# Attention keys and values as three products of split fp32r halves

### Which function is being tuned?

```
# x: 16 batches of 256 rows of 256; context: 16 x 120 x 256; all float32
score = einsum('nqh,hk,nlk->nql', layernorm(x), W_a, context)   # masked to a window
align = softmax(score) * gauss
ctx   = einsum('nql,nlh->nqh', align, context)
x     = x + tanh(concat([ctx, layernorm(x)]) @ W_c.T)
x     = x + ffn(layernorm(x))        # 8 experts of width 512, the two best of each row
```

### What was edited?

Keys are computed for two batches at once, in every second step (240 columns). Context, the centred `W_a` and the value half of `W_c` are split into a high half (rounded to fp32r) and the rest, and each product becomes three fp32r products. ScalarE rounds and VectorE subtracts: the weights once at the start, the context of two batches a step ahead, in every second step. `W_c` is loaded in two halves, and the second batch of context is loaded ahead of the positions and lengths. Values move to another PSUM bank, which the routing's row numbers share, and waits for that are added.

```diff
# SyncE
             load_cx(0)
+            load_cx(1)
             sp.dma_start(cond[:, :], ...
             sp.dma_start(leni[:, :], ...
# ScalarE
+            def context_high(k):
+                for b in (2 * k, 2 * k + 1):
+                    act.wait_ge(s_cx[b % CR], landed_cx(b))
+                if k >= 2:
+                    act.wait_ge(s_v, 2 * k - 2)
+                act.activation(cxh[:, k % 2, :, :, :], cx_raw[:, 2 * k % CR:2 * k % CR + 2, :, :],
+                               ACT.Copy).then_inc(s_cxh, 1)
...
+                if s == -1:
+                    act.wait_ge(s_wac, 2)
+                    for c in range(DC):
+                        act.activation(wah[:, c, :], wa_raw[:, c, :], ACT.Identity,
+                                       bias=wsum[:, c:c + 1]).then_inc(s_wah, 1)
+                    context_high(0)
+                if here(a) and a % 2 == 0 and a + 2 < NB:
+                    context_high(a // 2 + 1)
...
-                    act.wait_ge(s_k, after(n))
-                    act.wait_ge(s_s, room(n, 1))
-                    act.activation(kn[:, :, :], psK, ACT.Copy, scale=-1.0).then_inc(s_kn, 1)
+                    if n % 2 == 0:
+                        act.wait_ge(s_k, n // 2 + 1)
+                        act.wait_ge(s_s, n)
+                        act.activation(kn[:, :, :], psK, ACT.Copy, scale=-1.0).then_inc(s_kn, 1)
...
+                if s == -1:
+                    act.wait_ge(s_wv, 16)
+                    act.activation(wvh[:, :, :], wv_raw[:, :, :], ACT.Copy).then_inc(s_wvh, 1)
# VectorE
-            dve.tensor_tensor(wa[:, :, :], wa[:, :, :], wsum[:, :].unsqueeze(2).to_broadcast([P, DC, D]),
-                              ALU.add).then_inc(s_wac, 1)
+            dve.wait_ge(s_wah, DC)
+            for c in range(DC):
+                dve.scalar_tensor_tensor(out=wal[:, c, :], in0=wa_raw[:, c, :], scalar=wsum[:, c:c + 1],
+                                         in1=wah[:, c, :].bitcast(F32), op0=ALU.add,
+                                         op1=ALU.subtract).then_inc(s_wal, 1)
+
+            def context_low(k):
+                dve.wait_ge(s_cxh, after(k))
+                two = slice(2 * k % CR, 2 * k % CR + 2)
+                dve.tensor_tensor(cx[:, two, :, :], cx_raw[:, two, :, :], cxh[:, k % 2, :, :, :].bitcast(F32),
+                                  ALU.subtract).then_inc(s_cxl, 1)
+
+            context_low(0)
...  # behind en:
+                if here(a) and a % 2 == 0 and a + 2 < NB:
+                    context_low(a // 2 + 1)
...
                     masks()
                     outside(0)
+                    dve.wait_ge(s_wvh, 1)
+                    dve.tensor_tensor(wvl[:, :, :], wv_raw[:, :, :], wvh[:, :, :].bitcast(F32),
+                                      ALU.subtract).then_inc(s_wvl, 1)
                     dve.wait_ge(s_mean, 2)
# TensorE
-                    for m in range(DC):
-                        for c in range(DC):
-                            mm = pe.matmul(psK[:, m, :], wa[:, c, m * P:(m + 1) * P], cx[:, n % CR, c, :],
-                                           start=c == 0, stop=c == DC - 1)
-                    mm.then_inc(s_k, 1)
+                    if n % 2 == 0:
+                        keys(n // 2)
...
-                    for c in range(DC):
-                        mm = pe.matmul(psV[0:L, :], cx[:, n % CR, c, :], wc[:, c, :], start=c == 0, stop=c == DC - 1)
-                    mm.then_inc(s_v, 1)
+                    values(n)
...
+            def keys(k):
+                pe.wait_ge(s_cxh, after(k))
+                pe.wait_ge(s_kn, k)
+                now = 2 * k % CR
+                for m in range(DC):
+                    i = 0
+                    for wpart, xpart in ((0, 0), (0, 1), (1, 0)):
+                        if m == 0 and xpart == 1:
+                            pe.wait_ge(s_cxl, after(k))
+                        if k == 0 and m == 0 and wpart == 1:
+                            pe.wait_ge(s_wal, DC)
+                        for c in range(DC):
+                            two = cxh[:, k % 2, :, c, :] if xpart == 0 else cx[:, now:now + 2, c, :]
+                            mm = pe.matmul(psK[:, m, :], (wah, wal)[wpart][:, c, m * P:(m + 1) * P], two,
+                                           start=i == 0, stop=i == 3 * DC - 1)
+                            i += 1
+                mm.then_inc(s_k, 1)
+
+            def values(n):
+                pe.wait_ge(s_wvl, 1)
+                pe.wait_ge(s_vg, n)
+                if n >= 5:
+                    pe.wait_ge(s_q8, (n - 3) // 2)
+                i = 0
+                for xpart, wpart in ((0, 0), (0, 1), (1, 0)):
+                    for c in range(DC):
+                        one = cxh[:, n // 2 % 2, n % 2, c, :] if xpart == 0 else cx[:, n % CR, c, :]
+                        mm = pe.matmul(psV[0:L, :], one, (wvh, wvl)[wpart][:, c, :], start=i == 0, stop=i == 3 * DC - 1)
+                        i += 1
+                mm.then_inc(s_v, 1)
```

### What does the profiler show before the change?

The page is one execution under the profiler, slowest core; times in us unless marked ns, Lnnn a source line. Parts: engine busy times, 40 slices in busy tenths (PEclk is TensorE's granted clock), DMA queues, the critical chain, the costliest instruction groups (busy, mean ns, idle before and its releaser), DMA issues.

```text
span 466.4 us, 11091 instructions
## 1 busy us (share of the span) xinstructions
PE 450.3 (97%) x3500; PEld 432.4 (93%) x3500; DVE 345.9 (74%) x922; ACT 280.6 (60%) x529; POOL 213.5 (46%) x184
## 2 busy tenths in 40 slices
PE   5999999999999998999999999999999999999994
PEld 5898999999899998999999999999999999998883
DVE  5898787778888888676777677677767767766871
ACT  2556556556676656665666666566666656666771
POOL 3122676678657486524333422432342244255842
PEclk9999999999999999999999999999999999999998
DMA  7786778986343485523523442353244234223413
GB/s 237 251 278 168 277 251 290 311 292 202 107 138 103 69 246 130 103 48 50 91 39 58 74 68 48 51 88 51 48 72 71 48 51 80 36 37 61 56 22 36
DMA packets 39688, 55.21 MB, mean 118 GB/s; under 512 B 4432, under 2 KB 35280, under 8 KB 38608
## 3 DMA queue, kind: packets, MB, share of 16 engines
q1 hardware_dynamic: 25776, 35.49, 24.6%
q0 software_dynamic: 13296, 18.23, 23.1%
q10 hardware_dynamic: 560, 0.79, 0.5%
HBM read 29.44 MB, written 25.05 MB: 117 GB/s over the span
## 4 chain that ended last, share of the span: by engine, by line
PE 88%; DVE 7%; DMA 1%; ACT 1%; issue 1%; POOLq 0%; SPq 0%; ACTq 0%; DVEq 0%
PE psY L1687 19%; PE psHa L1664 19%; PE psHb L1664 19%; PE psO L1557 5%; PE psO L1581 3%; PE psX L1647 3%; PE psSE L1524 2%; PE psR L1609 2%; PE psKV L1536 2%; PE psKV L1563 2%; PE psHb L1701 2%; PE psHa L1701 2%; PE psY L1750 2%; DMA leni<-length 1%; PE psX2T L1599 1%
## 5 line engine op out<-in xcount | busy, mean ns | idle before, releaser
L598 POOL DMA_INDIRECT out_rows<-yb,meta x71 | 115.6, 1628 | 174.8 <-ACT yb L762 135.7
L1110 DVE TENSOR_TENSOR stage<-w,stage 128x1024 fp32r<-128x1024 f32 x70 | 85.7, 1225 | 31.7 <-ACT stage L734 31.3
L1664 PE MATMUL psHb<-xt,stage 128*128 128x256 f32 x768 | 99.7, 286 | 0.4 <-ACT th L713 0.4
L1664 PE MATMUL psHa<-xt,stage 128*128 128x256 f32 x768 | 97.7, 283 | 1.0 <-DVE xt L1100 1.0
L1687 PE MATMUL psY<-w,ht 128*128 x768 | 97.8, 283 | 0.7 <-DVE ht L1120 0.4
L1664 PEld LDWEIGHTS psHa<-xt,stage 128*128 128x128 f32 x768 | 94.4, 192 | 1.2 <-DVE xt L1100 1.2
L1687 PEld LDWEIGHTS psY<-w,ht 128*128 128x128 f32 x768 | 94.5, 192 | 1.1 <-issue 1.1
L1664 PEld LDWEIGHTS psHb<-xt,stage 128*128 128x128 f32 x768 | 93.9, 191 | 0.5 <-issue 0.5
L571 POOL DMA_INDIRECT expert_rows<-x,idx x64 | 65.1, 1017 | 37.1 <-DVE idx L996 21.4
L734 ACT ACTIVATE stage<-w 128x1024 fp32r x70 | 74.0, 1059 | 6.9 <-issue 2.9
L1116 DVE TENSOR_TENSOR sil<-sil,psHb 128x512 f32<-128x512 f32 x32 | 22.0, 687 | 43.1 <-ACT sil L749 43.1
(11 more groups left out here) (204 smaller groups left out, 634.6 us busy)
## 6 DMA issues: line engine op xcount, KB each, us to landing
xb<-expert_rows SPq DMA_DIRECT2D x32, 272.0 KB, 3.5
w<-w_experts SPq DMA_DIRECT2D x8, 1024.0 KB, 7.6
w<-w_experts SPq DMA_DIRECT2D x8, 512.0 KB, 5.4
out_rows<-x SPq DMA_DIRECT2D x16, 256.0 KB, 3.1
x<-x_in SPq DMA_DIRECT2D x15, 256.0 KB, 4.2
expert_rows<-tail SPq DMA_DIRECT2D x9, 272.0 KB, 3.4
cx<-context SPq DMA_DIRECT2D x16, 120.0 KB, 4.0
out_rows<-yb,meta POOLq DMA_INDIRECT x71, 4.2
```

Of the source, the lines that this page charges most:

```text
L598: pool.indirect_dma_start(out_d, bass.IndirectOffsetOnAxis(ap=meta[:, k % MR, h, NE:NE + 1].bitcast(I32), axis=0), yb[:, k % 2, h, :], Non ...
L1110: dve.tensor_tensor(staged(j, h)[:, 1, :, :], w12[:, ds(e, 1), :, h * PAIR:(h + 1) * PAIR].rearrange("p a b c -> p (a b) c"), staged(j, h) ...
L1664: mm = pe.matmul(psH[h][:, m, side, :], stage[h][:, wpart, 2 * c + side, m * P:(m + 1) * P], xt2[:, j % 2, xpart, c, :], start=n == 0, sto ...
```

### How fast was the old version?

| | |
|---|---|
| median of 3 runs | 468.21 us (467.98 to 468.94) |
| profiled execution, its time and its span | 468.26 us, 466.4 us |
| granted TensorE clock, mean | 0.996 |
| TensorE busy | 450.3 us (97%) |
| VectorE busy | 345.9 us (74%) |
| ScalarE busy | 280.6 us (60%) |
| busy in 40 slices of 11.7 us, TensorE | 5999999999999998999999999999999999999994 |
| busy in 40 slices, VectorE | 5898787778888888676777677677767767766871 |

### Did it help?

The kernel now needs 0.8% more time.

| | before | after |
|---|---|---|
| median | 468.14 us (9 runs, 467.70 to 468.94) | 471.58 us (9 runs, 470.20 to 477.95) |
| ratio, 95% interval | | 1.008 (1.0052 to 1.0108) |
| span of the profiled execution | 466.4 us | 468.9 us |
| TensorE busy | 450.3 us (97%) | 447.6 us (95%) |
| VectorE busy | 345.9 us (74%) | 351.1 us (75%) |

A forecast was written before the change was run, and what follows sets the result against it. TensorE was taken to bound the kernel until about 123 us, if VectorE's weights come in time. Eight pairs save 5.0 us, the start loses 2 to 3.5: net about 2.2, giving 466.0 us, range 463.4 to 469.2.

The forecast's parts named there:

- the steady steps: Loop until about 123 us, TensorE almost without gaps: cheaper keys and values save 5.0 us over eight pairs.
- The cost of the products: Keys and values on TensorE: 1.44 us against 1.78 and 0.72 against 0.86, saving 0.62 us a pair of steps.
- The feared higher cost of fp32r products with 240 columns: Keys on TensorE: 0.2 us or more a product, at least 2.4 us a pair, time about 474 us; slower 0.20.
- The start: Before the first projection: lengths about 0.4 us later, value weights' split ahead of first values; 2 to 3.5 us lost.
- Eight pairs at 0.62 us: All pairs of steps in the loop: each saves 0.34 + 0.28 = 0.62 us of TensorE, together 5.0 us.
- the reason behind the sum: Steps without keys: 1.0 us shorter; VectorE's spared wait for row numbers roughly pays for its added subtraction of context.
- the rival: Loop, from the experiments: added context splits on VectorE and ScalarE hold it, time stays 470 us or more; no chance given.

### Why was the prediction wrong?

The prediction said 466.0 us, faster; the change takes 471.58 us against 468.14, slower by 0.8%. Its sum was 5.0 us won in the steady steps less 2 to 3.5 us lost at the start. In the two profiled executions the start lost 4.5 us, and from there to the end of the span only 2.0 us came back. Both terms were wrong.

**The cost of the products: nearly right.** It was said that keys of two batches would take 1.44 us instead of 1.78, values 0.72 instead of 0.86, together 0.62 us a pair of steps. Keys took 1.44 us, values 0.79 us, and an undisturbed pair of steps became 0.54 us shorter. The feared higher cost of fp32r products with 240 columns did not come.

**The start: a step that failed, by its size.** The prediction named the right chain (lengths, masks, split of the value weights, first values, scores, rows, projection, some of it at a lower clock) and put it at 2 to 3.5 us. The first projection started 4.41 us later (17.43 against 13.02 us). Of this 0.94 us is masks that ended later, where 0.4 us was allowed for the lengths; they landed 1.35 us later. The other 3.47 us is values, scores and rows, which now run behind the masks and the split. With TensorE's wait for the value weights filled by products of no use, they took 2.11 us; so 1.36 us is the slow clock, which the prediction named and gave no size. TensorE was almost idle from 12 to 14 us, and from 14.6 to 18.0 us its granted clock was 0.50, 1.2 GHz of its 2.4; with the wait filled it stayed at 1.00. The Trainium skill (TensorE: Matmul & The Clock Gate, What's actually happening) says that activity releases the throttle and that an idle engine falls to 1.2 GHz; the trace agrees, with 0.50 behind the gap and 1.00 where it was filled.

**This start is the main cause of the loss.** With the value weights split ahead of the masks, and nothing else changed, the first projection started at 14.29 us instead of 17.43 us and the kernel took 467.87 us, 1.0006 of the time before (0.9976 to 1.0035). So the loss was a matter of order in the first 14 us, not of the products. Most of it is the wait itself: at step 12 that kernel was 3.45 us ahead of the changed one, and the kernel with the wait filled only 1.10 us, though its values had started 0.43 us later than the changed kernel's.

**Eight pairs at 0.62 us: the other step that failed.** Three pairs became longer instead of shorter, which takes 3.0 us from the 5.0. The first pair, partly at the slow clock, became 0.36 us longer; with the wait filled it took 13.46 us instead of 14.97, against 14.61 before the change.

In steps 2 and 3 the reason behind the sum failed: that the step without keys is 1.0 us shorter, and that a wait which VectorE is spared roughly pays for its added subtraction. VectorE makes masks of later batches there as well. The step without keys took 7.48 us against 7.42 us, TensorE waiting for VectorE, and the pair became 0.57 us longer. With the subtraction taken out of all later pairs the step without keys still took 7.48 us, the other one 7.76 us instead of 8.26; steps 1 to 12 took 81.13 us instead of 81.77 us, and the whole still 470.95 us. So the rival, that VectorE's splits of context hold the loop, does not explain the loss.

What holds the third pair was not foreseen: context is needed earlier. It is rounded a step ahead on ScalarE, in order with everything else. In steps 10 and 11, with the DMA engines 89% busy, a context took 8.1 us to land and the rounding waited 1.15 us; that pair became 0.23 us longer.

**What keeps the change from winning when the start is put in order.** Even with the value weights split ahead of the masks, the first scores were 2.56 us later than before the change (12.93 against 10.37 us), since keys start at 7.64 us behind the second batch's context instead of 5.65 us, and the first keys take 2.94 us instead of 1.85. That cost of working on two batches at once, which the prediction does not have, and the pairs of steps 2 and 3 and of steps 10 and 11 use up most of what the products save; that this is all of it is not shown.

Open: why times of the changed kernel spread so much (470.2 us and up, where the kernel before stays within 467.7 to 468.9). The mean granted clock of its runs goes from 0.986 to 0.998, but three runs at 0.996 to 0.998, as before the change, still took 470.87 to 472.40 us. The mean does not settle it, since with VectorE's subtraction taken out the scores took 1.70 us, as slow as with the clock at 0.50, while it read 1.00. The landing of the first contexts is another likely source; no run separates the two. Each trace is of one execution.

### What carries over to other kernels?

A preparation that saves work in every step stands once at the start, and there its price is not its duration but its place: ask for each prepared operand which in-order queue makes it, what stands ahead of it there, and what TensorE then does late. Put it into a gap of that engine ahead of the long waits; here moving the split of the value weights, 0.69 us of VectorE's work, ahead of the masks moved the first projection by 3.1 us. Price a gap of TensorE at the start with the slower clock behind it, and work on two batches at once with the later of their two transfers. Count a saving of TensorE only in steps that TensorE paces: the step that lost its keys while VectorE made masks took 7.48 us against 7.42 us.

### What did the hardware show that was not expected?

- When a transfer lands at the start does not follow from its place in the order of issue alone. Lengths issued 0.48 us later (2.66 against 2.18 us) landed 1.35 us later; but in the run that issued them at 2.18 us again, ahead of the second context, they landed later still, at about 10.4 us. In the same run the second context, issued about 0.95 us later, came into use 3.9 us later (10.87 against 6.94 us). The Trainium skill (DMA: Bandwidth & Descriptors, Issuing engines are not separate DMA queues) says that transfers of all issuing engines run on the same 16 DMA engines and interleave. The trace fits, with a DMA share of 0.92 between 2 and 4 us in that run while rows, weights and contexts were all in flight; that this sharing made the delay is not shown.
- A single gap of 1.81 us (TensorE 0.19 us busy between 12 and 14 us) was followed by half the clock for 3.4 us (14.6 to 18.0 us).
- The granted clock of the profile can read 1.00 while products run at about half speed: eight of the first keys' products took 1.70 us (8.67 to 10.37 us), 0.21 us each, where later ones take 0.12 us; and scores took 1.70 us instead of 0.89 us in the run without VectorE's subtraction. Why is not shown; compare the duration of like products as well as the column.
- fp32r products of 240 columns with 128 columns of weights take 0.12 us each (12 in 1.44 us), the same as those of 256 columns (24 in 2.88 us).
